# First-layer weights of the list tiles less their last row, the bias in that row's place

## The chip, the cores and the metric

One NeuronCore of one Trainium2 chip runs the kernel, once per execution. The metric is the device time of that execution in microseconds, here the median of three runs. The core has TensorE (PE), VectorE (DVE), ScalarE (ACT), GpSimd (POOL) and SyncE (SP), which each follow a program of their own and meet at semaphores, and 16 DMA engines that they share.

## The reference

`x` is 4 x 512 tokens of 128 features. It goes through four blocks, each on a layer norm of `x` and added to it: causal attention of 16 heads, a mixture of 8 experts (two for each token) with one shared expert, a scan block, and the mixture again with the same weights.

```python
x = x + attn(_layernorm(x), Wq, Wk, Wv, Wo, bo)
x = x + ffn(_layernorm(x), ...)
x = x + scan(_layernorm(x), ...)
x = x + ffn(_layernorm(x), ...)

def ffn(x, ...):                                   # D=128, H=512, E=8, TOP_K=2
    scores = sigmoid(xf @ Wg.T + bg + bias)
    top_scores, top_idx = top_k(scores, 2)         # weights[t, e] = score or 0
    h = gelu(einsum('td,ehd->teh', xf, W1) + b1)
    eo = einsum('teh,edh->ted', h, W2) + b2
    return gelu(xf @ Ws1.T + bs1) @ Ws2.T + bs2 + einsum('ted,te->td', eo, weights)
```

The layer norm has no gain and no offset, so the 128 features of a normed token add to zero.

## The kernel before

Attention works on 32 head pairs (4 batches of 8). For pair n, PE makes scores, DVE takes their row maxima (L1875) and splits each into two 16-bit parts (`split_max`, L1884), PE turns them (L1325), ACT copies them into `max_rows` (L978), and SP loads them as two extra rows of the queries (`place_max`, L623, two loads of 2 x 4 x 128 elements for a pair). PE's second scores of the pair (`scores_T`, L1340) wait for these loads, ACT's exponentials (L955) for those, and the values are weighed with them (L1365). PE runs two pairs ahead with the first scores and no further. POOL rotates queries and keys of batches 1 to 3 (`rope`, L768 to L777); SP places their parts row by row (`place_some`, L603, twelve loads of 128 KB per batch).

SP's queue is written out by hand: for each pair n its two maxima, then placements if n is in `SLOTS_IN`, then from pair 2 on one or two `fill` loads (L628) of 260 KB that write empty rows to DRAM. Between the pairs DVE also finds the largest magnitude of the raw weights `w1` and `w2` in 16 pieces (`find_tops`, L1915, at pairs 2 to 13, w1 first), POOL joins those over the partitions, and from pair 17 on ACT and DVE write the weights as two 16-bit parts, scaled by a power of two (`take_high_weights`, `take_low_weights`). SP then stores w1's parts to DRAM, tile by tile.

The mixture: each token's two rows are scattered into lists by expert in DRAM (`split_rows` L860, L861 and `scatter` L875 on POOL). `map_tiles` on DVE counts the lists and makes the numbers of 39 tiles of 128 rows. In `tiles` every engine then loops over them. For tile s, SP loads the tile's w1 parts and its rows, PE turns the rows (L1601) and multiplies in `up` a bias product (L1607: `bias_rows`, which POOL makes in `bias_table`, by `which`, which `map_tiles` makes with L2099) and twelve products of 128 columns (L1613); ACT applies the gelu (L1155) and writes the high part (L1160), DVE the low part (L2136); PE multiplies in `down` (L1627, L1628), DVE adds the halves (L2144), and POOL scatters the results to DRAM (L884). PE's order is turn(k), up(k - 1), down(k - 3). Afterwards they are gathered and combined. This runs twice, once for each mixture. The shared expert has its own products and its own bias in ACT's gelu.

Features are written in two 16-bit parts as well, scaled by `X_SCALE`, 2 to the 12th; a product takes high by high, low by high and high by low.

```python
                    pe.matmul(ps[:, to, :], bias_rows[0:BIAS_ROWS, :], which[0:BIAS_ROWS, s, :].unsqueeze(2).broadcast_to([BIAS_ROWS, C, P]),
                              start=True, stop=False, skip_group_check=True)
```

Of the kernel before, what the change touches and what calls it, by code (L numbers as in the profile page):

```python
# [14 lines left out]
P = 128  # L15
# [31 lines left out]
TOPS_TO = [0, 0, 0, 1, 2, 4, 5, 6, 8, 9, 10, 12, 13, 14] + [16] * (PAIRS - 13)  # L47
HIGH_FROM, LOW_FROM = 17, 18
# [9 lines left out]
PIECE = X * F // PIECES  # L58
PRODUCTS = [(0, 0), (1, 0), (0, 1)]
# [75 lines left out]
BIAS_ROWS = 3 * E * C  # L135
# [4 lines left out]
MOD_AT = ONES_AT + E  # L140
PART_AT = MOD_AT + C
TOK_AT = PART_AT + 3
# [114 lines left out]
def hybrid_block_kernel(nc, x_in, wqkv_in, wo_in, bo_in, w1_in, b1_in, w2_in, b2_in, wg_in, gate_rows_in,  # L257
                        a_in, bm_in, cm_in, dv_in, wdt_in, conv_in, win_in, win_rows_in, wout_in, b1e_in, grids_in,
                        counts_in,
                        cos_in, sin_in, fold_in, ident_dram, neg_eye_in, mask_qk_in, mask_kq_in, out):  # L260
    with ExitStack() as ctx:
# [36 lines left out]
        bias_rows = sb("bias_rows", [P, P], BF16)  # L298
# [85 lines left out]
        which = part(weighed, 7 * NT, [NT, C], BF16)  # L384
# [28 lines left out]
        bias_tmp = heads_arena[:, 2048:2048 + 2 * P]  # L413
# [6 lines left out]
        bias_parts = k_words[:, 3 * L:3 * L + P].bitcast(BF16).rearrange("p (a f) -> p a f", a=2)  # L420
# [3 lines left out]
        b1e = rope_s[:].rearrange("p t d -> p (t d)")[0:BIAS_ROWS, 0:P]  # L424
# [75 lines left out]
        bias_ready = sem("bias_ready")  # L500
# [91 lines left out]
        def _(sp):  # L592
# [64 lines left out]
            sp.dma_start(b1e, b1e_in).then_inc(late_in, 16)  # L657
# [69 lines left out]
        def _(pool):  # L727
# [12 lines left out]
            nc.gpsimd.memset(bias_rows[:].bitcast(I32), 0)  # L740
# [54 lines left out]
            rope(1)  # L795
            add_bias(2)
# [36 lines left out]
            def bias_table():  # L833

                pool.wait_ge(scales_ready, 1)
                pool.wait_ge(late_in, 80)
                rows = slice(0, BIAS_ROWS)
                scaled, rest = (bias_tmp[rows, i * P:(i + 1) * P] for i in range(2))
                high, low = bias_parts[rows, 0, :], bias_parts[rows, 1, :]
                link(nc.gpsimd.tensor_scalar(scaled, b1e, up_scale[rows], X_SCALE, ALU.mult, ALU.mult))  # L840
                link(nc.gpsimd.tensor_copy(high, scaled))
                link(nc.gpsimd.tensor_tensor(rest, scaled, high, ALU.subtract))
                link(nc.gpsimd.tensor_copy(low, rest))
                link(nc.gpsimd.tensor_tensor(rest, rest, low, ALU.subtract))
                link(nc.gpsimd.tensor_scalar(rest, rest, grids[rows, PART_AT + 2:PART_AT + 3], None, ALU.mult))
                link(nc.gpsimd.tensor_scalar(scaled, low, grids[rows, PART_AT + 1:PART_AT + 2], None, ALU.mult))
                link(nc.gpsimd.tensor_tensor(rest, rest, scaled, ALU.add))
                link(nc.gpsimd.tensor_scalar(scaled, high, grids[rows, PART_AT:PART_AT + 1], None, ALU.mult))
                nc.gpsimd.tensor_tensor(bias_rows[rows, :], rest, scaled, ALU.add).then_inc(bias_ready, 1)

            def split_rows(r, b):
# [42 lines left out]
            bias_table()  # L894
# [375 lines left out]
        def _(pe):  # L1270
# [311 lines left out]
            def tiles(r, expert):  # L1582
# [21 lines left out]
                def up(s):  # L1604
# [795 lines left out]
```

## Time and profile before

| | |
|---|---|
| median of 3 runs | 582.79 us (580.1 to 585.45) |
| the profiled execution's own time | 581.71 us |
| its span, first to last instruction | 579.9 us |
| mean granted TensorE clock | 0.924 of full |
| busy: PE / DVE / ACT / POOL | 494.3 / 440.6 / 334.3 / 270.5 us |
| list tiles, PE's first product to its last | about 297 to 361 and 492 to 556 us |
| DMA | 76.14 MB, mean 131 GB/s |

The profile is of one execution. A row of a timeline gives the start in us, the duration, the engine (SPq is SP's queue of DMA issues), the line and operation, what is written and read, how often, and in brackets the idle time ahead of it and who ended it. `heads_arena` holds the queries and keys of attention, `arena` the raw weights and later the tiles. A row of the stretches gives each engine's busy time, then the granted clock as a share of full, the mean busy share of the 16 DMA engines, and what they moved.

### The profile page before, as it was taken

The page shows a single profiled execution, that of the slowest core. Times are in us where ns is not written, and L with a number is a line of the kernel's source. Part 1 is how long each engine was busy: PE and PEld are TensorE (multiplying, and loading weights), DVE is VectorE, ACT ScalarE, POOL GpSimd, SP SyncE. Part 2 cuts the span into 40 slices and gives each one's busy share as a digit, 9 for nine tenths or more (in the row PEclk, how much of TensorE's full clock was granted, in tenths as well). Part 3 has the DMA queues.
Part 4 walks back from the last instruction along what each step waited for, and adds up shares of the span by engine and source line. Part 5 has one row for each costly group of instructions (what it writes and reads, how often), then busy time and mean ns, then how long its engine had stood idle before and what let it go on. Part 6 is the DMA issues. An engine that isn't in the chain of part 4 may idle for free.

```text
span 579.9 us, 14218 instructions
## 1 busy us (share of the span) xinstructions
PE 494.3 (85%) x4979; PEld 323.5 (56%) x4981; DVE 440.6 (76%) x1162; ACT 334.3 (58%) x509; POOL 270.5 (47%) x247
## 2 busy tenths in 40 slices
PE   7898879987988876968899999679999996999940
PEld 2445446554655545734578888224445653888830
DVE  5659796778688869677549988299899873899846
ACT  1337556553676773156448888054577770888830
POOL 5509560009000006578707667274364672368760
PEclk9989998997999996578899999997999998999995
DMA  4863532432341346011356883599210114796716
GB/s 124 230 263 94 167 103 61 133 91 65 94 130 29 86 123 202 10 42 47 124 160 190 251 264 113 152 225 201 33 38 6 38 47 123 213 292 195 233 48 212
DMA packets 85708, 76.14 MB, mean 131 GB/s; under 512 B 9645, under 2 KB 72614, under 8 KB 85382
## 3 DMA queue, kind: packets, MB, share of 16 engines
q1 hardware_dynamic: 76320, 57.86, 37.3%
q0 software_dynamic: 4544, 9.38, 4.7%
q10 hardware_dynamic: 4774, 7.98, 3.9%
q8 instruction: 42, 0.69, 0.5%
q14 instruction: 28, 0.23, 0.2%
HBM read 37.88 MB, written 30.88 MB: 119 GB/s over the span
## 4 chain that ended last, share of the span: by engine, by line
PE 30%; DVE 8%; issue 4%; POOL 4%; DMA 3%; ACT 2%; SPq 1%; POOLq 0%; DVEq 0%; ACTq 0%
PE ps L1613 9%; PE ps L1627 6%; PE ps L1628 3%; PE ps L1607 3%; POOL rows_dram L875 3%; PE ps L1483 2%; DMA arena<-y_dram 2%; PE ps L1601 1%; DVE x_all L2165 1%; PE ps L1561 1%; DVE x_all L2161 1%; PE ps L1699 1%; PE ps L1689 1%; DMA y_dram<-arena,goes_to 1%; SPq L713 1%
## 5 line engine op out<-in xcount | busy, mean ns | idle before, releaser
L884 POOL DMA_INDIRECT y_dram<-arena,goes_to x78 | 92.4, 1185 | 64.9 <-DVE goes_to L2124 35.3
L1875 DVE TENSOR_REDUCE max_words<-ps 128x2 f32<-128x256 f32 (+3 forms) x128 | 98.1, 818 | 25.6 <-PE ps L1316 25.5
L955 ACT ACTIVATE probs<-ps 128x768 f32<-128x768 f32 (+1 forms) x96 | 81.0, 886 | 47.7 <-PE ps L1345 47.6
L730 POOL TENSOR_TENSOR rstd<-var_eps,minus_half 128x4 f32<-128x4 f32 x16 | 17.5, 1092 | 143.8 <-DVE var_eps L1842 143.8
L875 POOL DMA_INDIRECT rows_dram<-probs,idx x64 | 67.2, 1050 | 24.2 <-issue 18.3
L1155 ACT ACTIVATE arena<-ps,up_back 128x512 f32<-128x512 f32 x78 | 53.5, 686 | 32.4 <-PE ps L1613 32.0
L1613 PE MATMUL ps<-arena 128*128 128x128 f16 x936 | 64.9, 219 | 0.3
L2136 DVE SCALAR_TENSOR_TENSOR probs<-arena,hid_scale,probs 128x512 f16<-128x512 f32 x78 | 58.6, 752 | 8.3 <-ACT probs L1160 4.2
L1613 PEld LDWEIGHTS ps<-arena 128*128 128x128 f16 x936 | 58.7, 98 | 10.1 <-issue 0.9
L1627 PE MATMUL ps<-w,probs 128*128 x312 | 60.1, 273 | 3.3 <-DVE probs L2136 3.1
L1160 ACT ACTIVATE probs<-arena,hid_scale 128x512 f16<-128x512 f32 x78 | 56.3, 722 | 2.5
L1628 PE MATMUL ps<-w,probs 128*128 x312 | 55.8, 219 | 0.0
L1483 PE MATMUL ps<-w,ident_f 128*128 128x512 f16 x144 | 41.5, 410 | 9.0 <-issue 4.5
L1340 PE MATMUL ps<-heads_arena 64*128 64x512 bf16 (+3 forms) x256 | 37.5, 307 | 12.3 <-ACT probs L955 7.5
L1311 PE MATMUL ps<-heads_arena 62*128 62x128 bf16 (+3 forms) x256 | 37.9, 314 | 9.5 <-DVE max_words L1875 7.9
L1365 PE MATMUL ps<-probs,v_tok 128*32 128x256 f32 (+3 forms) x512 | 43.6, 458 | 2.6 <-ACT probs L955 2.6
L2144 DVE TENSOR_REDUCE arena<-ps 128x128 f32<-128x256 f32 x78 | 33.1, 424 | 9.2 <-PE ps L1628 3.1
L1316 PE MATMUL ps<-mask_qk,neg_eye 64*128 64x128 bf16 x512 | 35.5, 223 | 0.0
L1627 PEld LDWEIGHTS ps<-w,probs 128*128 128x128 f16 x312 | 30.5, 98 | 7.7 <-issue 4.9
L1345 PE MATMUL ps<-mask_kq,neg_eye 64*128 64x128 bf16 x512 | 31.8, 219 | 0.0
L1111 ACT ACTIVATE arena<-ps,b,up_back 128x512 f32<-128x512 f32 x32 | 23.1, 770 | 14.8 <-DVE arena L2109 8.3
L1365 PEld LDWEIGHTS ps<-probs,v_tok 128*32 128x32 f32 x512 | 21.4, 113 | 16.8 <-issue 8.1
(242 smaller groups left out, 1049.5 us busy)
## 6 DMA issues: line engine op xcount, KB each, us to landing
arena<-weights_dram SPq DMA_DIRECT2D x78, 256.0 KB
rows_dram<-grids SPq DMA_DIRECT2D x64, 260.0 KB, 4.0
heads_arena<-q_words SPq DMA_DIRECT2D x45, 128.0 KB, 2.4
qk_sb<-rows_dram SPq DMA_DIRECT2D x78, 65.0 KB
arena<-in_w ACTq DMA_DIRECT2D x2, 2304.0 KB
weights_dram<-w SPq DMA_DIRECT2D x2, 1152.0 KB, 8.0
arena<-y_dram SPq DMA_DIRECT2D x16, 128.0 KB, 5.1
arena<-y_dram ACTq DMA_DIRECT2D x16, 128.0 KB, 4.9
```

The lines of the kernel that those rows point to most:

```text
L875: nc.gpsimd.indirect_dma_start(rows_dram[r].ap(), bass.IndirectOffsetOnAxis(ap=idx[:, r, b, t, k:k + 1], axis=0), xrow_words_of(r, b)[:, t ...
L884: nc.gpsimd.indirect_dma_start(y_dram.ap(), bass.IndirectOffsetOnAxis(ap=goes_to[:, n % AT_GO:n % AT_GO + 1], axis=0), y_t[:, n % YT, :], ...
L955: nc.scalar.activation(probs[:, n % 2, :, PROB_AT[u]:PROB_AT[u] + size], ps[:, of:of + 2, 0:size], ACT.Exp).then_inc(slot_free[slot_of(("T ...
L1155: nc.scalar.activation(hid_t[:, n % HT, :], ps[:, of, :], ACT.Gelu, scale=up_back[:]).then_inc(bank_free[of], 1)
L1160: nc.scalar.activation(hid16_t[:, n % HT, 0, :], hid_t[:, n % HT, :], ACT.Identity, scale=hid_scale[:]).then_inc(high_t_ready, 1)
L1365: mm = pe.matmul(ps[group:group + OW, PV_BANK, j * P:L], v_flat[:, at_v:at_v + OW], probs[:, n % 2, h, at[j]:at[j] + L - P * j], start=(p ...
L1483: pe.matmul(ps[:, to, :], ident_f16[:], w1[:, 0, 0, :], start=True, stop=True, skip_group_check=True)
L1613: mm = pe.matmul(ps[:, to, c * P:(c + 1) * P], w1t[:, s % WT, w, c * P:(c + 1) * P], xgT[:, n % GT, v, :], start=False, stop=(v == 1), ski ...
L1627: pe.matmul(halves, hid16_t[:, n % HT, 0, c * P:(c + 1) * P], parts, start=(c == 0), stop=False, skip_group_check=True)
L1628: mm = pe.matmul(halves[:, 0, :], hid16_t[:, n % HT, 1, c * P:(c + 1) * P], parts[:, 0, :], start=False, stop=(c == C - 1), skip_group_che ...
L1875: ins = nc.vector.tensor_reduce(max_words[:, n % 2, :, t], ps[:, of:of + 2, o:o + keys], AX.X, ALU.max)
L2136: nc.vector.scalar_tensor_tensor(hid16_t[:, n % HT, 1, :], hid_t[:, n % HT, :], hid_scale[:], hid16_t[:, n % HT, 0, :], ALU.mult, ALU.subt ...
```

## The change

The features of a token add to zero, so feature 127 is minus the sum of the others, and a weight row 127 can be taken off all others. The change does that on the chip for the eight experts' first layer: SP loads the last row, 4096 numbers, into 127 partitions (`last_w1`, in the place of w1's parts, which are not yet written); POOL subtracts it from the raw weights in two halves. Row 127 of the raw weights then holds the bias, which the host puts there; column 127 of a list row's high part holds `X_SCALE`, of its low part 0 (`set_constants`), and the splits write 127 columns. The shared expert's rows stay as they were. The product of L1607, POOL's `bias_table`, DVE's `which` and the load of the biases are gone. DVE looks for w2's largest magnitude first, and each piece of w1 waits for its half.

```diff
+LAST_W1_IN = 3
+TOPS_OF = [(k, piece) for k in (1, 0) for piece in range(PIECES)]
 ...
-        b1e = rope_s[:].rearrange("p t d -> p (t d)")[0:BIAS_ROWS, 0:P]
+        last_w1 = w1[:].rearrange("p w e f -> p (w e f)").bitcast(F32)[0:D - 1, 0:E * F]
 ...
                 if n in SLOTS_IN:
                     place_some(*SLOTS_IN[n])
+                if n == LAST_W1_IN:
+                    sp.dma_start(last_w1, last_w1_in.broadcast_to([D - 1, E * F])).then_inc(last_w1_loaded, 16)
                 if n == FILLS_FROM:
 ...
-            sp.dma_start(b1e, b1e_in).then_inc(late_in, 16)
 ...
             add_bias(1)
             rope(1)
+            pool.wait_ge(last_w1_loaded, 16)
+            for half in range(2):
+                of = slice(half * E * F // 2, (half + 1) * E * F // 2)
+                raw = arena[0:D - 1, of]
+                nc.gpsimd.tensor_tensor(raw, raw, last_w1[:, of], ALU.subtract).then_inc(less_last, 1)
             add_bias(2)
             rope(2)
 ...
-            def bias_table():
 ...
+            def set_constants(rows):
+
+                nc.gpsimd.memset(rows[:, :, :, D - 1], X_SCALE)
+                link(nc.gpsimd.memset(rows[:, :, :, 2 * D - 1], 0.0))
 ...
-                high, low = (xrow_of(r, b)[:, :, k * D:(k + 1) * D] for k in range(2))
-                link(nc.gpsimd.tensor_copy(high, xf_of(r, b)))
-                nc.gpsimd.tensor_tensor(low, xf_of(r, b), high, ALU.subtract).then_inc(rows_ready, 1)
+                if g == 0:
+                    set_constants(xrow4)
+                high, low = (xrow_of(r, b)[:, :, k * D:(k + 1) * D - 1] for k in range(2))
+                tokens = xf_of(r, b)[:, :, 0:D - 1]
+                link(nc.gpsimd.tensor_copy(high, tokens))
+                nc.gpsimd.tensor_tensor(low, tokens, high, ALU.subtract).then_inc(rows_ready, 1)
 ...
             for b in range(B - 1):
                 split_rows(0, b)
-            bias_table()
+            pool.wait_ge(pv_made, PAIRS)
+            set_constants(xrow)
 ...
                     to = give2(("up", r, s))
-                    pe.matmul(ps[:, to, :], bias_rows[0:BIAS_ROWS, :], which[0:BIAS_ROWS, s, :].unsqueeze(2).broadcast_to([BIAS_ROWS, C, P]),
-                              start=True, stop=False, skip_group_check=True)
 ...
-                            mm = pe.matmul(ps[:, to, c * P:(c + 1) * P], w1t[:, s % WT, w, c * P:(c + 1) * P], xgT[:, n % GT, v, :], start=False, stop=(v == 1), skip_group_check=True)
+                            mm = pe.matmul(ps[:, to, c * P:(c + 1) * P], w1t[:, s % WT, w, c * P:(c + 1) * P], xgT[:, n % GT, v, :], start=((w, v) == (0, 0)), stop=(v == 1), skip_group_check=True)
 ...
-                if n == 0:
+                if (k, piece) == TOPS_OF[0]:
                     dve.wait_ge(ffn_in, 16 * len(ffn_loads))
+                if k == 0:
+                    dve.wait_ge(less_last, 1 if (piece + 1) * PIECE <= E * F // 2 else 2)
 ...
-                for c in range(C):
-                    nc.vector.tensor_scalar(which[:, :, c], expert_of[:], grids[:, MOD_AT + c:MOD_AT + c + 1], None, ALU.is_equal)
 ...
-        "w1": w1.transpose(2, 0, 1),
+        "w1": np.concatenate([w1[:, :, 0:D - 1].transpose(2, 0, 1), np.concatenate([b1[0:E], w1[E:, :, D - 1]], 0)[None]], 0),
 ...
-        "b1e": np.tile(a["L0_ffn_b1"].reshape(E * C, P), (3, 1)),
+        "last_w1": w1[0:E, :, D - 1].reshape(1, E * F),
```

What SP issues from pair 0 on, before (max_rows are the maxima, grids the fills, q_words the placements):

```order
L623 DMA heads_arena<-max_rows 2x4x128 x6
L628 DMA rows_dram<-grids 128x4x130 x2
L623 DMA heads_arena<-max_rows 2x4x128 x2
L628 DMA rows_dram<-grids 128x4x130 x2
L623 DMA heads_arena<-max_rows 2x4x128 x2
L603 DMA heads_arena<-q_words 16x8x512 x6
```

and now:

```order
L619 DMA heads_arena<-max_rows 2x4x128 x6
L624 DMA rows_dram<-grids 128x4x130 x2
L619 DMA heads_arena<-max_rows 2x4x128 x2
L640 DMA w<-in_last_w 127x4096
L624 DMA rows_dram<-grids 128x4x130 x2
L619 DMA heads_arena<-max_rows 2x4x128 x2
L599 DMA heads_arena<-q_words 16x8x512 x6
```

The load of the last row stands behind the maxima of pair 3 and ahead of two fills and the maxima of pair 4.

What POOL does from the end of batch 1's rotation to the next one, before (x_all is the residual, rope_c and q_words belong to the rotation):

```order
L774 TENSOR_TENSOR rope_s<-rope_c,q_words 128x1024
L775 CAST q_words<-rope_s 128x1024
L777 TENSOR_TENSOR q_words<-rope_s,q_words 128x1024
L750 TENSOR_TENSOR x_all<-x_all,bo 128x512
L768 TENSOR_TENSOR rope_c<-q_words,k_words 128x1024
```

and now:

```order
L770 TENSOR_TENSOR rope_s<-rope_c,q_words 128x1024
L771 CAST q_words<-rope_s 128x1024
L773 TENSOR_TENSOR q_words<-rope_s,q_words 128x1024
L796 TENSOR_TENSOR arena<-arena,w 127x2048 x2
L746 TENSOR_TENSOR x_all<-x_all,bo 128x512
L764 TENSOR_TENSOR rope_c<-q_words,k_words 128x1024
```

Two subtractions of 2048 elements a partition stand between the two rotations.

What PE does for one tile in the loop, before (arena holds the tile's w1, weighed the map `which`):

```order
L1601 MATMUL ps<-ident_f,qk_sb 128x128 x2
L1607 MATMUL ps<-weighed,bias_rows 128x512
L1613 MATMUL ps<-arena 128x128 x12
L1627 ISA
L1627 MATMUL ps<-w,probs 128x256
```

and now:

```order
L1592 MATMUL ps<-ident_f,qk_sb 128x128 x2
L1602 MATMUL ps<-arena 128x128 x12
L1616 ISA
L1616 MATMUL ps<-w,probs 128x256
L1617 MATMUL ps<-w,probs 128x128
```

The product of 512 columns is gone from each of 78 tiles, and nothing else moved there.

## Rows read from the trace of the kernel before

**Rows 1.** Chain of waits that ended last, whole span: shares by line.

```profile
by line: PE ps L1613 8.6%; PE ps L1627 5.8%; issue 3.7%; PE ps L1628 2.8%; PE ps L1607 2.7%; POOL rows_dram L875 2.6%; PE ps L1483 2.2%; DMA arena<-y_dram 1.8%; PE ps L1601 1.4%; DVE x_all L2165 1.0%; PE ps L1561 1.0%; DVE x_all L2161 1.0%;
```

**Rows 2.** Busy time by stretch, first round of tiles: end clock, DMA share, GB/s.

```profile
301.00:360.00 59.00, 58.84 (x813) 52.82 (x812) 53.06 (x141) 49.81 (x72) 38.77 (x34) 1.00 0.71 217
```

**Rows 3.** Timeline of PE in the list tiles, 320 to 322 us.

```profile
319.92 0.38 PE L1607 MATMUL ps<-weighed,bias_rows 96*128 96x512 bf16 x1
320.14 0.83 PE L1613 MATMUL ps<-arena 128*128 128x128 f16 x12
...
321.58 0.38 PE L1607 MATMUL ps<-weighed,bias_rows 96*128 96x512 bf16 x1
```

**Rows 4.** Timeline of PE in attention: pair 4's second scores, batch 1's first scores.

```profile
61.18 0.39 PE L1340 MATMUL ps<-heads_arena 64*128 64x512 bf16 x2
...
70.31 0.23 PE L1311 MATMUL ps<-heads_arena 62*128 62x128 bf16 x2
```

**Rows 5.** Timeline of ACT at the start of the list tiles.

```profile
299.74 0.67 ACT L1155 ACTIVATE arena<-ps,up_back 128x512 f32<-128x512 f32 x1
...
301.07 0.67 ACT L1155 ACTIVATE arena<-ps,up_back 128x512 f32<-128x512 f32 x1
```

**Rows 6.** Timeline of DVE at the start of the list tiles.

```profile
301.20 0.75 DVE L2136 SCALAR_TENSOR_TENSOR probs<-arena,hid_scale,probs 128x512 f16<-128x512 f32 x1 [0.25 <-ACT probs L1160]
...
302.53 0.75 DVE L2136 SCALAR_TENSOR_TENSOR probs<-arena,hid_scale,probs 128x512 f16<-128x512 f32 x1
```

**Rows 7.** Timeline of POOL at the end of the first round's tiles.

```profile
365.74 0.97 POOL L884 DMA_INDIRECT y_dram<-arena,goes_to  x1 [0.30 <-issue]
```

**Rows 8.** Timeline of POOL, 0 to 300 us.

```profile
45.78 2.35 POOL L768 TENSOR_TENSOR rope_c<-q_words,k_words 128x1024 f32<-128x1024 f32 x1
...
59.60 1.28 POOL L750 TENSOR_TENSOR x_all<-x_all,bo 128x512 f32<-128x512 f32 x1
...
240.90 1.03 POOL L730 TENSOR_TENSOR rstd<-var_eps,minus_half 128x4 f32<-128x4 f32 x1 [3.08 <-DVE var_eps L1842]
```

**Rows 9.** Timeline of DVE where the tiles are mapped, first and second round.

```profile
276.67 0.71 DVE L2099 TENSOR_SCALAR weighed<-weighed,grids 128x39 bf16<-128x39 f32 x4
...
481.05 0.71 DVE L2099 TENSOR_SCALAR weighed<-weighed,grids 128x39 bf16<-128x39 f32 x4
```

**Rows 10.** Timeline of SP's queue, 29 to 61 us: issues of loads.

```profile
29.80 13.94 SPq L623 DMA_DIRECT2D heads_arena<-max_rows  x6
...
49.77 1.06 SPq L623 DMA_DIRECT2D heads_arena<-max_rows  x2
...
54.40 1.05 SPq L623 DMA_DIRECT2D heads_arena<-max_rows  x2
```

**Rows 11.** DMA queues, 28 to 36 us: packets, MB, share of 16 engines.

```profile
q10 hardware_dynamic: 335, 3.24, 97.8%
```

**Rows 12.** DMA queues, 42.0 to 44.6, then 44 to 47.5 us with its 40 slices.

```profile
q1 hardware_dynamic: 20, 0.00, 0.7%
...
DMA  0000000049999998999999999999951000000000
...
q1 hardware_dynamic: 1066, 0.53, 54.3%
```

**Rows 13.** Waits, 28 to 44 us: us in total, times, longest.

```profile
PEld ps L1340 <- DMA heads_arena<-max_rows: 0.4, 1, 0.4
```

**Rows 14.** Busy time by stretch, 84 to 92 us (columns as in Rows 2).

```profile
84.00:88.00 4.00, 1.95 (x36) 1.01 (x30) 4.00 (x6) 2.02 (x3) 1.18 (x2) 1.00 0.51 140
88.00:92.00 4.00, 3.89 (x35) 2.91 (x39) 2.49 (x8) 1.24 (x3) 0.00 (x0) 0.57 0.00 0
```

**Rows 15.** Timeline of DVE in attention.

```profile
46.29 1.86 DVE L1884 TENSOR_TENSOR max_words<-max_words 128x8 bf16<-128x8 f32 x1
...
63.41 0.17 DVE L1884 TENSOR_TENSOR max_words<-max_words 128x8 bf16<-128x8 f32 x1
...
90.21 0.74 DVE L1915 TENSOR_REDUCE tops_part<-arena 128x1 f32<-128x576 f32 x1
```

More of the change, by code:

```diff
@@ L134 @@
 IN_RANGE = "a tile's expert is a count of at most E, its rows lie below E + 1 lists"
-BIAS_ROWS = 3 * E * C
 S_AT = TILES_OF
@@ L139 @@
 ONES_AT = BASE_AT + E
-MOD_AT = ONES_AT + E
-PART_AT = MOD_AT + C
-TOK_AT = PART_AT + 3
+TOK_AT = ONES_AT + E
 FILL_AT = TOK_AT + B * TT
@@ L257, in hybrid_block_kernel @@
 def hybrid_block_kernel(nc, x_in, wqkv_in, wo_in, bo_in, w1_in, b1_in, w2_in, b2_in, wg_in, gate_rows_in,
-                        a_in, bm_in, cm_in, dv_in, wdt_in, conv_in, win_in, win_rows_in, wout_in, b1e_in, grids_in,
+                        a_in, bm_in, cm_in, dv_in, wdt_in, conv_in, win_in, win_rows_in, wout_in, last_w1_in, grids_in,
                         counts_in,
@@ L297, in hybrid_block_kernel @@
         x_all = sb("x_all", [P, B, TT, D])
-        bias_rows = sb("bias_rows", [P, P], BF16)
         grids = sb("grids", [P, GRIDS])
@@ L383, in hybrid_block_kernel @@
         tile_row, weight_row, tile_expert = (weighed[:, NT * i:NT * (i + 1)].bitcast(I32) for i in range(4, 7))
-        which = part(weighed, 7 * NT, [NT, C], BF16)
         expert_of, tiles_past, first_row, list_end = (weighed[:, NT * i:NT * (i + 1)] for i in range(4))
@@ L412, in hybrid_block_kernel @@
         routeT4 = q_words[0:X, 0:B * L].rearrange("p (a l) -> p a l", a=B)
-        bias_tmp = heads_arena[:, 2048:2048 + 2 * P]
         z_even, z_odd = part(v_flat[:], 0, [2, L]), part(q_words, 0, [2, L])
@@ L499, in hybrid_block_kernel @@
         map_ready = sem("map_ready")
-        bias_ready = sem("bias_ready")
+        last_w1_loaded = sem("last_w1_loaded")
+        less_last = sem("less_last")
         own_high_ready = sem("own_high_ready")
@@ L739, in _ @@
             nc.gpsimd.memset(v_tok[:, :, :, :, 2 * VW + HD:2 * VW + HD + 1], 1.0).then_inc(pads_set, 1)
-            nc.gpsimd.memset(bias_rows[:].bitcast(I32), 0)
             nc.gpsimd.memset(ones[:], 1.0)
@@ L831, in residual @@
                 nc.gpsimd.tensor_tensor(x_all[:, b], x_all[:, b], xsf[:, b], ALU.add).then_inc(residual_ready, 1)
-            def bias_table():
[L835 to L849, printed above, removed]
+            def set_constants(rows):
+                nc.gpsimd.memset(rows[:, :, :, D - 1], X_SCALE)
+                link(nc.gpsimd.memset(rows[:, :, :, 2 * D - 1], 0.0))
             def split_rows(r, b):
@@ L1094, in last_rows_high @@
                 act.wait_ge(scattered[B - 3], 16 * 2 * TT * 2)
-                nc.scalar.copy(xrow_of(1, B - 1)[:, :, 0:D], xf_of(1, B - 1)).then_inc(last_high_ready, 1)
+                nc.scalar.copy(xrow_of(1, B - 1)[:, :, 0:D - 1], xf_of(1, B - 1)[:, :, 0:D - 1]).then_inc(last_high_ready, 1)
             def gates(r, b):
@@ L1491, in scan_constants @@
                 pe.wait_ge(wb_ready, 1)
-                pe.wait_ge(late_in, 80)
+                pe.wait_ge(late_in, 64)
                 for c in range(2):
@@ L1582, in tiles @@
             def tiles(r, expert):
-                pe.wait_ge(bias_ready, 1)
                 to = bank_of(("tr", r, 0))
@@ L1664, in scan_step @@
                 read2(("wa",))
-                pe.wait_ge(late_in, 80)
+                pe.wait_ge(late_in, 64)
                 read2(("sw",))
@@ L2000, in _ @@
                 for piece in range(TOPS_TO[n], TOPS_TO[n + 1]):
-                    find_tops(piece // PIECES, piece % PIECES)
+                    find_tops(*TOPS_OF[piece])
                 if n == 13:
@@ L2051, in last_rows_low @@
                 dve.wait_ge(last_high_ready, 1)
-                high, low = (xrow_of(1, B - 1)[:, :, v * D:(v + 1) * D] for v in range(2))
-                nc.vector.tensor_tensor(low, xf_of(1, B - 1), high, ALU.subtract).then_inc(last_rows_ready, 1)
+                high, low = (xrow_of(1, B - 1)[:, :, v * D:(v + 1) * D - 1] for v in range(2))
+                nc.vector.tensor_tensor(low, xf_of(1, B - 1)[:, :, 0:D - 1], high, ALU.subtract).then_inc(last_rows_ready, 1)
             def place(r, b):
@@ L2178, in direct_weights @@
             def direct_weights():
-                dve.wait_ge(late_in, 80)
+                dve.wait_ge(late_in, 64)
                 nc.vector.tensor_tensor(win_dv, win[:, ED:2 * ED], dv_rows, ALU.mult).then_inc(win_dv_ready, 1)
@@ L2333, in shape_constants @@
     grids[:, ONES_AT:ONES_AT + E] = 1.0
-    for c in range(C):
-        grids[:, MOD_AT + c] = np.where((rows < BIAS_ROWS) & (rows % C == c), rows // C % E, -1)
-    grids[:, PART_AT:PART_AT + 3] = rows[:, None] // (E * C) == np.arange(3)[None, :]
     grids[:, TOK_AT:TOK_AT + B * TT] = SPARE + 2 * (rows[:, None] + P * np.arange(B * TT))
```

1 line of the change is left out of this document (removed).

## The prediction

> **What bounds the kernel now.** I began with the chain of work that ended last [rows 1]: it holds PE's lines of the list tiles, L1613, L1627 and L1628, and among them L1607, the bias product, with 2.7% of the span, 15.7 us. The busy time by stretch [rows 2] says why: in a stretch of 59 us of the first round of list tiles PE is busy 58.84 us at the full granted clock, while VectorE, ScalarE and the DMA engines have room (53 and 50 us, a share of 0.71). The second round reads alike. PE's rows of one tile [rows 3] give its period and the place of the product: L1607 starts at 319.92 and again at 321.58, 1.66 us later; the first product of L1613 follows it at 320.14, so the bias product holds PE for 0.22 us of each tile.
>
> The attention stage ahead of it is bound otherwise: PE, VectorE, ScalarE and short loads hand each other one head pair after the other (L1340 starts pair 4 at 61.18 [rows 4]). Its loads go through SP's queue in a fixed order. There the change puts in a large one.
>
> **The change, part by part.**
>
> *Bias product gone.* 39 tiles twice over lose 0.22 us each where PE is the bound. The first three of each round fall into the ramp, so 36 count: 2 x 36 x 0.22 = 15.8 us, close to the 15.7 of the chain. The period would be 1.44 us, if nobody else needs more. ScalarE started L1155 at 299.74 and 301.07 without a wait: 1.33 us a tile [rows 5]. VectorE went round from L2136 at 301.20 to the next at 302.53, 1.33 too [rows 6]. POOL's last stores take 0.97 and 0.30 ahead of each: 1.27 [rows 7]. DMA's share would be 0.71 x 1.66 / 1.44 = 0.82. So PE stays the bound, with 0.1 us to spare, and I take **-15.8**; if the thin margins cost as much as half of it, -8. At the end POOL's remaining stores come 1.27 apart, not 1.44, behind a faster PE; I give back 0.3 us a round, **+0.6**.
>
> *Table and maps gone.* POOL's table of biases stands ahead of the inverse root of 240.90, for which POOL idles 3.08 us until VectorE's variance comes [rows 8]; its removal is worth nothing, and the new memsets of 16 and 8 elements hide in the same gap. Without the cover they would cost some tenths. VectorE's four comparisons of L2099 take 0.71 us in each round [rows 9], of which some 0.1 lies over the instruction behind. In the second round the numbers that PE waits for follow them, in the first the low parts of the shared expert that ScalarE waits for: **-1.2** for both.
>
> *The rows of features.* POOL, ScalarE and VectorE now write 127 of 128 columns: the same instructions, nothing.
>
> *The new load.* SP issues it right behind the two loads of maxima of pair 3, which end at 50.83, and ahead of everything else; behind it stand two fills, and then the maxima of pair 4 at 54.40 [rows 10], without which PE can't start that pair at 61.18 [rows 4]. It is 127 rows of 16,384 bytes, 2.08 MB. What it costs depends on how many of the 16 DMA engines share it, and no row shows a load of 127 rows. The bounds: the two large weight loads on ScalarE's queue moved 3.24 MB in 97.8% of 8 us of 16 engines [rows 11], 25.9 KB per us and engine. On 16 engines the load is done in 5.0 us, at 57, before anyone asks; on one it takes 80.4 us.
>
> Two rows speak for one engine. Two loads of maxima, each with a target of 2 rows in 8 pieces, left 20 packets [rows 12]: 8 pieces and 2 ends each, if each engine leaves one end. The next stretch confirms that reading: its 1066 packets are one more such load, 10, and two fills of 128 rows in 512 pieces with 16 ends each, 1056. So eight pieces were not dealt out to eight engines: the 2 rows went whole to 2 engines, the 128 rows in equal shares to 16. 127 is prime: it has no equal shares but one. The nearest row is the load of 2 rows, and I take **one engine**.
>
> The Trainium skill (DMA: Bandwidth & Descriptors, "Why a DMA increments its semaphore by 16 and not by 1") states this as a rule: the engines of a transfer are the largest number up to 16 that divides the slowest dimension of both sides, and it names 127 partitions as a case of one engine. No run here has yet shown that case; by the rule the load takes the upper bound, and the sum comes out as below.
>
> The issues of the maxima of pairs 0 to 2 end at 43.74 [rows 10], the fill behind them moves data from the ninth slice of 87.5 ns after 44 on, 44.7 [rows 12]: 1 us. So the load's data starts at 51.8 and ends at 132.2. Every load of SP that uses the same engine stands behind it in the order of issue: first the two fills, 54.3% of 3.5 us or 1.9 us [rows 12], then pair 4's maxima, at 134.3. That small loads do stand behind large ones shows in the first maxima, issued at 29.80 during the weight loads, for which PE's load of L1340 waited at 39 [rows 10, 13]. PE, due at 61.18, is held for 73.1 us, and with it ScalarE and VectorE, who wait for its products, and SP, who waits for their maxima: **+73**. If the blocked engine is not one of the two of the maxima, the twelve placements of the next batch, shared by all 16, are held instead: they end near 139 (12 x 8 KB at 25.9, and a fill), PE wants them at 70.31 for the scores of that batch [rows 4], and the stall is 69.
>
> *PE after the stall.* When PE was half idle in 84 to 88, the granted clock was 0.57 in the next 4 us [rows 14]; after 73 idle us it starts at the lower level again. I take **+2**, bounds 0 and 4.
>
> *The subtraction.* Two instructions of 2048 elements on POOL, behind the second batch's rotation, whose first instruction takes 2.35 us for 1024 elements [rows 8]: 4.7 us each, 9.4 together, once the load has landed, 132 to 142. VectorE's split of the maxima, an instruction of 0.17 us, stood 1.86 us from 46.29 until POOL's 2.35 us instruction of 45.78 ended [rows 8, 15], so it can now be held up to 4.7 us twice. The split of 63.41 [rows 15] falls at 136.5 by the shift, 0.4 us ahead of the first subtraction's end: **+1**, bounds 0 and 5. The rotation of the third batch starts 3 us later against the pairs than before; its deadline is pair 16. VectorE's maxima of w1 now come behind those of w2: the ninth piece, the first that waits for the subtraction, stands at 90.21 [rows 15], 163 after the shift, 20 us behind the subtraction.
>
> *Sum*, on the profiled execution's own 581.7 (its span is 579.9; the median of the runs shown, 582.8, lies 0.2% above, their extremes 580.1 and 585.5): 581.7 - 15.8 + 0.6 - 1.2 + 73 + 2 + 1 = 641.3, say **641 us**.
>
> **The rivals.**
>
> *The load is shared by all engines* (other side). Against it: eight pieces on two engines [rows 12]. For it: every larger load of the kernel does run on all of them [rows 11]. It decides as soon as the load lands before 61 us, that is from nine engines on: 80.4 / 9 = 8.9. Then nothing waits for it, POOL subtracts from 59.6 to 69.0, and the time is 581.7 - 15.8 + 0.6 - 1.2 + 1 = 566.
>
> *A few engines*, three or four: 20 to 27 us of load, PE held 13 to 20, and what the tiles give is used up: 580 to 588.
>
> *One engine, and the tiles do not go faster*, because ScalarE's and VectorE's waits for each other take the 0.1 us margins: the stall stands alone, 641 + 8 to 641 + 15, 649 to 656. For it speak the four instructions of VectorE that add to 1.67 us if their records are simply added; against it that its turn without waits was 1.33 [rows 6].
>
> **How the numbers follow.** One engine with faster tiles 0.82 (641 us), one engine without them 0.04, a few engines 0.04, all engines 0.10. The main case alone: the load at 26.6 instead of 25.9 KB per us or a stall only at the placements takes 2 to 6 us off, the clock and the split 3 at most; slower, they add 2 and 4, half-lost tiles 8. I take 630 to 653, which holds that case and part of the second, 0.82 or a little more. A measurement of this kernel can tell about 1%, 6 us, from no change. Faster by over 1%: the shared load, 0.10. Within 1%: most of a few engines, 0.03. Slower: 0.87.
>
> **What would show it.** Right: a stretch from 52 to 132 in which the DMA share is about 0.06 and 26 GB/s; PE idle there, with L1340 waiting for the loads of maxima; POOL's first subtraction at 132; tiles 1.44 us apart; the table's 3 us gap larger on POOL and unused. Wrong: POOL's subtraction at 59.6 and no pause of PE says that the load was shared, and the forecast falls whole; a pause that ends well before 130 puts it on more engines than one; tiles at 1.66 show another bound there.

## The result, and the profile after

The changed kernel takes 650.35 us (median, 645.64 to 654.1) against 584.46 us for the kernel before in the same runs: 1.1125 times as long, 95% interval 1.108 to 1.1169. Ratios leave out slow runs, which are over 1.5% above the fastest of the same kernel, and medians do not, so the two can differ, as they do most in e9 below. The forecast was 641, with a range of 630 to 653. The profiled execution took 652.66 us, with a span of 650.5; the one before had 581.71 and 579.9, so the two traces stand 70.6 us apart.

The page of the profile after shows it at once, in its 40 slices of 16.3 us each: the fifth to the eighth digit of PE are zeros, the granted clock falls to 0.5 in them, and DMA is nearly idle too.

```profile
PE   7777000077887898876869899887899999699860
...
PEclk9999555569999799997679899998689989899995
DMA  3950010053334151245011578829930001478836
```

The waits of 55 to 150 us (total, times, longest) name who stood still and for what. ScalarE waits for PE, PE for the loads of maxima, POOL for the new load:

```profile
ACT probs L947 <- PE ps L1337: 75.7, 3, 73.2
...
PE ps L1332 <- DMA heads_arena<-max_rows: 71.9, 1, 71.9
POOL arena L796 <- DMA w<-in_last_w: 71.1, 1, 71.1
```

SP's timeline tells why the loads of maxima are late. Behind the new load (L640, issued in 0.43 us) SP takes 33.5 us to issue two fills, and 43.1 for the next two loads of maxima. In the kernel before, a pair of fills at this place took 0.95 us and a pair of maxima 1.05 [rows 10]. So SP itself stood behind the load, and not only the transfers that it had issued. Of the kernel before:

```profile
50.87 0.95 SPq L628 DMA_DIRECT2D rows_dram<-grids  x2
```

and of the changed kernel:

```profile
50.94 1.05 SPq L619 DMA_DIRECT2D heads_arena<-max_rows  x2
52.03 0.43 SPq L640 DMA_DIRECT2D w<-in_last_w  x1
52.51 33.48 SPq L624 DMA_DIRECT2D rows_dram<-grids  x2
86.03 43.13 SPq L619 DMA_DIRECT2D heads_arena<-max_rows  x2
```

The DMA queues between 100 and 130 us: 0.82 MB in 30 us, 27 GB/s, and SP's queue fills 6.4% of 16 engines. One engine of 16 is 6.25%.

```profile
DMA packets 60, 0.82 MB, mean 27 GB/s; under 512 B 10, under 2 KB 10, under 8 KB 10
## 3 DMA queue, kind: packets, MB, share of 16 engines
q1 hardware_dynamic: 60, 0.82, 6.4%
```

Then three engines go on together (timelines of PE, POOL and VectorE). PE starts pair 4 at 134.31, where it was 61.18 before [rows 4]; POOL begins the subtraction at 131.85; and VectorE's split of the maxima, L1873, usually short, stands 3.68 us until the subtraction ends at 140.82.

```profile
134.31 0.61 PE L1332 MATMUL ps<-heads_arena 64*128 64x512 bf16 x2 [71.89 <-DMA heads_arena<-max_rows]
...
131.85 8.97 POOL L796 TENSOR_TENSOR arena<-arena,w 127x2048 f32<-127x2048 f32 x2 [71.14 <-DMA w<-in_last_w]
...
137.17 3.68 DVE L1873 TENSOR_TENSOR max_words<-max_words 128x8 bf16<-128x8 f32 x1
```

In the list tiles PE's rows now come 1.44 us apart (396.63, 398.08, 399.52), but not everywhere. Around tile 26 there are pauses that the trace puts down to nobody ("issue"):

```profile
396.63 0.83 PE L1602 MATMUL ps<-arena 128*128 128x128 f16 x12
...
398.08 0.83 PE L1602 MATMUL ps<-arena 128*128 128x128 f16 x12
...
407.63 0.83 PE L1602 MATMUL ps<-arena 128*128 128x128 f16 x12 [0.74 <-issue]
410.21 0.83 PE L1602 MATMUL ps<-arena 128*128 128x128 f16 x12 [0.98 <-issue]
412.30 0.83 PE L1602 MATMUL ps<-arena 128*128 128x128 f16 x12 [0.49 <-issue]
```

SP's queue at that place has a hole of 3.0 us, from the end of the issue of 404.15 to that of 407.50, and another of 3.1 us ends at 403.07. There SP reads the numbers of the next 13 tiles, 13 per hole, into its registers (first those of the rows, then those of the weights); such instructions are not shown as rows. Each round has four such holes for 13 numbers, two at tile 13 and two at tile 26. In this trace six of the eight last 3.0 to 3.3 us, but the second one at tile 13 only 1.2 and 1.3 us; that of the first round is the hole between the first two rows below.

```profile
383.05 0.89 SPq L684 DMA_DIRECT2D qk_sb<-rows_dram  x1
385.12 0.33 SPq L676 DMA_DIRECT2D arena<-weights_dram  x1
...
403.07 0.33 SPq L684 DMA_DIRECT2D qk_sb<-rows_dram  x1
403.58 0.33 SPq L676 DMA_DIRECT2D arena<-weights_dram  x1
404.15 0.33 SPq L684 DMA_DIRECT2D qk_sb<-rows_dram  x1
407.50 0.33 SPq L676 DMA_DIRECT2D arena<-weights_dram  x1
408.07 0.33 SPq L684 DMA_DIRECT2D qk_sb<-rows_dram  x1
```

PE's rows of the line of twelve products say how much the tiles gained (for each round the shortest, median and longest duration in ns, then the first and last start). Of the kernel before:

```profile
L1613 PE MATMUL ps<-arena x468: 216/219/220, 297.5 to 360.8; 128*128 128x128 f16 x156
...
L1613 PE MATMUL ps<-arena x468: 216/219/220, 492.0 to 555.3; 128*128 128x128 f16 x156
```

and of the changed kernel:

```profile
L1602 PE MATMUL ps<-arena x468: 216/219/219, 370.6 to 429.1; 128*128 128x128 f16 x156
...
L1602 PE MATMUL ps<-arena x468: 216/219/314, 564.2 to 625.6; 128*128 128x128 f16 x156
```

These starts divide each span. "Between" is from the last product of the first round to the first of the second; "rounds" is the sum of both. All from one profiled execution of each kernel, the experiments below included:

| kernel | first product | round 1 | between | round 2 | tail | rounds | span |
|---|---|---|---|---|---|---|---|
| before | 297.5 | 63.3 | 131.2 | 63.3 | 24.6 | 126.6 | 579.9 |
| changed | 370.6 | 58.4 | 135.1 | 61.5 | 24.9 | 119.9 | 650.5 |
| e1, 128 rows | 298.6 | 58.4 | 129.6 | 59.5 | 24.7 | 117.9 | 570.8 |
| e2, load alone | 369.2 | 63.3 | 131.5 | 64.0 | 25.1 | 127.2 | 653.0 |
| e3, 124 rows | 321.0 | 57.5 | 130.8 | 59.9 | 25.2 | 117.4 | 594.3 |
| e4, other queue | 368.3 | 58.3 | 131.6 | 61.8 | 24.7 | 120.1 | 644.6 |
| e5, e1 and groups of 5 | 302.0 | 60.9 | 129.1 | 62.5 | 24.1 | 123.4 | 578.6 |
| e6, before and groups of 5 | 295.0 | 63.4 | 131.6 | 63.2 | 24.8 | 126.6 | 577.9 |
| e7, e5 and a product | 298.5 | 63.1 | 133.9 | 63.5 | 24.1 | 126.6 | 583.1 |
| e8, e5 and one number | 299.7 | 56.0 | 134.6 | 58.5 | 23.2 | 114.5 | 572.0 |
| e9, e1 and one number | 300.0 | 58.3 | 131.2 | 58.9 | 24.7 | 117.2 | 573.0 |
| e10, before, numbers twice | 296.2 | 73.6 | 134.5 | 76.2 | 24.7 | 149.8 | 605.2 |

Before to changed: +73.1 up to the first product, -4.9 and -1.8 in the rounds, +3.9 between them, +0.3 behind: 70.6 us.

### The profile page after: what moved, and what is told of

The parts are those of the page before. It is cut to its first block and busy times, and to the rows that moved or that the text cites. A ratio compares the mean times of both kernels' runs of the same rounds, so it can differ in the third digit from the quotient of the medians.

```text
span 650.5 us, 14046 instructions
## 1 busy us (share of the span) xinstructions
PE 481.4 (74%) x4901; PEld 316.5 (49%) x4903; DVE 437.8 (67%) x1154; ACT 334.0 (51%) x509; POOL 268.2 (41%) x242
## 5 line engine op out<-in xcount | busy, mean ns | idle before, releaser
L875 POOL DMA_INDIRECT y_dram<-arena,goes_to x78 | 87.5, 1122 | 61.8 <-DVE goes_to L2113 31.8
L1332 PE MATMUL ps<-heads_arena 64*128 64x512 bf16 (+3 forms) x256 | 38.9, 316 | 85.5 <-DMA heads_arena<-max_rows 73.5
L1147 ACT ACTIVATE arena<-ps,up_back 128x512 f32<-128x512 f32 x78 | 53.5, 686 | 24.6 <-PE ps L1602 23.4
L1332 PEld LDWEIGHTS ps<-heads_arena 64*128 64x128 bf16 x256 | 12.8, 96 | 98.8 <-issue 78.6
L1602 PEld LDWEIGHTS ps<-arena 128*128 128x128 f16 x936 | 55.7, 98 | 9.0 <-issue 8.9
L2133 DVE TENSOR_REDUCE arena<-ps 128x128 f32<-128x256 f32 x78 | 32.7, 419 | 9.0 <-PE ps L1617 9.0
L796 POOL TENSOR_TENSOR arena<-arena,w 127x2048 f32<-127x2048 f32 x2 | 9.0, 4507 | 71.1 <-DMA w<-in_last_w 71.1
```

The source lines that it names most:

```text
L875: nc.gpsimd.indirect_dma_start(y_dram.ap(), bass.IndirectOffsetOnAxis(ap=goes_to[:, n % AT_GO:n % AT_GO + 1], axis=0), y_t[:, n % YT, :], ...
L1147: nc.scalar.activation(hid_t[:, n % HT, :], ps[:, of, :], ACT.Gelu, scale=up_back[:]).then_inc(bank_free[of], 1)
L1332: pe.matmul(ps[:, to + h, o:o + size], kT[rows, a % 2, p, j * P:(j + 1) * P], q1T[rows, a % 2, p, j * P:L], start=True, stop=False)
```

## The experiments

**e1: the load with 128 rows.**

```diff
-last_w1 = w1[...].bitcast(F32)[0:D - 1, 0:E * F]
+last_w1 = w1[...].bitcast(F32)[:, 0:E * F]
-sp.dma_start(last_w1, last_w1_in.broadcast_to([D - 1, E * F]))
+sp.dma_start(last_w1, last_w1_in.broadcast_to([P, E * F]))
-nc.gpsimd.tensor_tensor(raw, raw, last_w1[:, of], ALU.subtract)
+nc.gpsimd.tensor_tensor(raw, raw, last_w1[0:D - 1, of], ALU.subtract)
```

> The changed kernel with one edit: the load of the broadcast row writes 128 partitions instead of 127 (the subtraction still takes 127). Theory, the load stood on one DMA engine because 127 rows have no equal shares: 128 rows go to 16 engines, the load is done about 5 us after its issue, PE does not wait at pair 4 (61 us), and the 73.1 us between the two traces at that place are gone: 652.7 - 73.1 = about 579.5, 0.99 to 1.00 of the kernel before; the rest of what the tiles should give stays lost in this run. Rival, the wait at pair 4 comes from the place in SP's order or from the subtraction behind the load, whatever the engines: about 650, 1.11. Second rival, POOL's subtraction at 59 to 69 us now holds VectorE and costs as much as it hid before: up to 5 us more than the theory, 585.

579.46 us, 0.9919 of the kernel before (0.9878 to 0.996): the one row more gives the stall back but for 1.5 us, which PE still waits for the maxima of pair 4. In its list of DMA issues (KB, us from issue to landing) the load lands after 9.9 us, not 5. SP's queue then kept the 16 engines busy for 94.8% of 10 us and moved 2.88 MB, more than the load's 2.1: the load shares them with the fills and placements issued behind it.

```profile
w<-in_last_w SPq DMA_DIRECT2D x1, 2048.0 KB, 9.9
...
63.56 0.39 PE L1332 MATMUL ps<-heads_arena 64*128 64x512 bf16 x2 [1.50 <-DMA heads_arena<-max_rows]
```

So all else in the change, together, is a gain of 0.4 to 1.2%, and not the 2.7% that the forecast counted for it. The trace is of the fastest of its ten executions, 573.06 us.

**e2: the load alone in the kernel before.**

```diff
+                if n == LAST_W1_IN:
+                    sp.dma_start(last_w1, last_w1_in.broadcast_to([D - 1, E * F])).then_inc(last_w1_loaded, 16)
                 if n == FILLS_FROM:
...
                     act.wait_ge(scales_ready, 1)
+                    act.wait_ge(last_w1_loaded, 16)
```

> The kernel before with the load of 127 rows alone, at the same place of SP's queue into the same bytes; no subtraction, bias product, table and maps as before (the data loaded is not used). Theory, the load alone makes the stall: 581.7 + 73.1 = 654.8, between 653 and 659 with a lower clock behind the stall, 1.12 to 1.13 of the kernel before; PE waits some 72 us at pair 4 for the loads of maxima. Rival, the new order of VectorE's maxima or the subtraction has a part in it: the stall is shorter than 65 us or the time below 648.

659.38 us, 1.1339 (1.1277 to 1.14), a little above the range of 653 to 659 and 1.12 to 1.13, and the same wait to the tenth:

```profile
PE ps L1346 <- DMA heads_arena<-max_rows: 71.9, 1, 71.9
```

The load makes the stall without any help from the subtraction or from VectorE's new order.

**e3: 124 rows and 3 rows.**

```diff
-sp.dma_start(last_w1, last_w1_in.broadcast_to([D - 1, E * F])).then_inc(last_w1_loaded, 16)
+for of in (slice(0, 124), slice(124, D - 1)):
+    sp.dma_start(last_w1[of], last_w1_in.broadcast_to([of.stop - of.start, E * F])).then_inc(last_w1_loaded, 16)
```

> The changed kernel with the load in two: 124 rows and then 3. If the number of engines is the largest up to 16 that divides the rows, 124 = 4 x 31 goes to 4 engines and 3 rows to 3: 31 x 16 KB at 25.9 KB per us take 19.6 us, from 51.8 to 71.4, the 3 rows, the fills and the maxima of pair 4 behind it to about 74.5, PE is held 13 us instead of 73: 579.5 + 13 = 592, 1.01 to 1.03 of the kernel before. Rival, every row count that is no multiple of 16 goes to one engine: 78 us of load, a stall of 71 to 73 us, about 650, 1.11. Second rival, odd counts alone are special and 124 rows are shared by all: about 580, 1.00.

598.02 us, 1.0292 (1.0227 to 1.0357). The stretches show 4 engines of 16, a share of 0.25 (the last three numbers are clock, DMA share and GB/s), and PE's wait for the maxima is 20.4 us:

```profile
64.00:68.00 4.00, 0.00 (x0) 0.00 (x0) 0.00 (x0) 0.00 (x0) 0.00 (x0) 0.58 0.25 82
68.00:72.00 4.00, 0.00 (x0) 0.00 (x0) 0.00 (x0) 0.00 (x0) 0.00 (x0) 0.50 0.25 82
...
PE ps L1333 <- DMA heads_arena<-max_rows: 20.4, 1, 20.4
```

124 = 4 x 31 runs on 4 engines, as its largest divisor up to 16 says; neither rival's time came out. The Trainium skill's rule (DMA: Bandwidth & Descriptors, "Why a DMA increments its semaphore by 16 and not by 1") is thereby seen at 127, 124 and 128 rows. My 13 us of stall were too few: 82 GB/s on 4 engines are 20.5 KB per us and engine, not the 25.9 of the forecast, 27 GB/s on one engine.

**e4: the load on ScalarE's queue.**

```diff
-                if n == LAST_W1_IN:
-                    sp.dma_start(last_w1, ...).then_inc(last_w1_loaded, 16)
...
                     copy_max(n + 1)
+                if n + 1 == LAST_W1_IN:
+                    nc.scalar.dma_start(last_w1, ...).then_inc(last_w1_loaded, 16)
...
             pool.wait_ge(last_w1_loaded, 16)
+            pool.wait_ge(ffn_in, 16 * len(ffn_loads))
```

The last line is a wait for the raw weights, which the order in SP's queue gave before.

> The changed kernel with the load of 127 rows issued on ScalarE's queue, behind its copy of the maxima of pair 3, so at the same time as before but no longer ahead of SP's loads in their queue. Theory A, what held PE was the order of one queue on one engine, and an engine serves the rings of two queues by turns: PE does not wait at pair 4; the load still takes 80 us to about 132, POOL subtracts from then on, and VectorE's ninth piece of maxima (90.2 us in the trace before), the first that needs the first half, waits for 136.4, with all behind it: about 46 us in place of 73, 652.7 - 73.1 + 46 = 626, 1.06 to 1.09 of the kernel before. Theory B, the engine works the load off ahead of all that comes later, whatever the queue: the stall at pair 4 stays some 72 us and the time 650, 1.11.

646.38 us, 1.1105 (1.1018 to 1.1191): the time that theory B gave, but not by its stall of 72 us at pair 4. PE waits for maxima three times, 5.3 us at pair 4, then 40.6 and 14.9. SP still takes 25.2 us for six placements, 15.0 for a fill, 21.7 for two loads of maxima:

```profile
59.76 25.21 SPq L599 DMA_DIRECT2D heads_arena<-q_words  x6
85.02 14.98 SPq L624 DMA_DIRECT2D rows_dram<-grids  x1
100.03 21.69 SPq L619 DMA_DIRECT2D heads_arena<-max_rows  x2
...
PE ps L1333 <- DMA heads_arena<-max_rows: 60.8, 3, 40.6
```

The DMA queues of 90 to 98 us show the turns that theory A spoke of:

```profile
q10 hardware_dynamic: 13, 0.21, 6.2%
q1 hardware_dynamic: 12, 0.01, 0.3%
```

13 packets of ScalarE's queue and 12 of SP's in 8 us: the shared engine seems to take one of each in turn, so that each small packet of SP waits for a row of 16 KB, about 0.62 us. A fill leaves 32 such pieces on each of 16 engines (512 / 16 [rows 12]), 20 us on this one by that count. Theory A had the turns and left out that price; another queue did not free the engine.

**e5: e1, and SP reads its numbers in groups of 5.**

```diff
-GROUPS = (0, 4, 13, 26, NT)
+GROUPS = (0, 4, 9, 14, 19, 24, 29, 34, NT)
```

> The load with 128 rows, and SP reads the list numbers into its registers in groups of 5 tiles instead of 9 and 13. In the changed kernel's trace PE's pauses in the list tiles (0.5 to 1.4 us each, 3 us in all in the first round, 5.6 in the second) follow two register loads of 13 numbers of 2.8 us each that SP makes at tiles 13 and 26 with only one tile's loads between them. Theory, these bunched register loads cost the pauses: with groups of 5 (about 1.1 us each) PE goes on at 1.44 us a tile, 7 us less than with 128 rows alone: 579.5 - 7 = 572, 0.975 to 0.985 of the kernel before. Rival, the pauses are transfers that come late because the DMA engines are at 0.8: the pauses stay, 0.99 to 1.00. Second rival, SP as a whole is too slow for 1.44 us: pauses spread over all tiles, 0.985 to 0.995.

574.81 us, 0.9849 (0.9806 to 0.9892), against 0.9919 for e1; the intervals still touch, and 0.9849 lies where the theory's range ends and the second rival's begins. So the time decides nothing between them. The one profile, of the slowest of the six executions (580.77 us), shows rounds that are no shorter than e1's (123.4 us against 117.9), with PE's pauses still there, now spread: in that execution bunching was not the whole cause, and the second rival, SP as a whole, fits better. One pause, and SP's rows ahead of it, where a single issue stood 1.95 us:

```profile
522.19 0.83 PE L1602 MATMUL ps<-arena 128*128 128x128 f16 x12 [1.79 <-issue]
...
517.75 0.33 SPq L676 DMA_DIRECT2D arena<-weights_dram  x1
518.31 0.33 SPq L684 DMA_DIRECT2D qk_sb<-rows_dram  x1
518.83 1.95 SPq L676 DMA_DIRECT2D arena<-weights_dram  x1
521.01 0.33 SPq L684 DMA_DIRECT2D qk_sb<-rows_dram  x1
```

**e6: the kernel before with groups of 5** (the same line of the diff).

> The kernel before with groups of 5 alone. At 1.66 us a tile PE waited 0.16 us in the first round behind the same register loads and not at all in the second, so every theory of them expects no change: 0.997 to 1.003. A gain of over 0.5% would say that they cost the kernel before something too, and that the gain of the other run isn't due to the shorter tiles.

582.71 us, 0.9984 (0.9956 to 1.0012): no change. At 1.66 us a tile the bunching of the register loads costs nothing.

**e7: e5 with a product of 512 columns put back.**

```diff
                     read2(("tr", r, s))
+                    pe.matmul(ps[:, to, :], ident_f16[:], w1[:, 0, 0, :], start=True, stop=True, skip_group_check=True)
                     for c in range(C):
```

> The load with 128 rows, groups of 5, and a product of 512 columns put back ahead of the twelve of each tile (its sums are thrown away: the next product starts the bank anew). Theory, the bias product costs PE 0.22 us of each tile where PE is the bound: tiles 1.66 us apart, 2 x 36 x 0.22 = 15.8 us more than without it, 572 + 16 = 588, 1.00 to 1.01 of the kernel before. Rival, other engines hold the tiles near 1.6 anyway: less than 8 us more.

587.89 us, 1.0063 (1.0033 to 1.0092), as the theory said; 13.1 us more than e5, of the 15.8 computed. The rounds are 126.6 us again, as before the change, and PE's pauses of "issue" are gone but for one of 0.3 us. So what holds the tiles shows only under a shorter tile. The run shows one thing more: with rounds as long as before, it is still 0.3 to 0.9% slower than the kernel before, about 3.7 us. In its trace 1.0 of that lies ahead of the first product and 2.7 between the rounds, where the clock was 0.91. The rest of the change, with the load of 128 rows, is thus no gain outside the tiles; why it costs was not tried.

**e8: e5 and one number per tile instead of two.**

```diff
-nc.vector.tensor_scalar(weight_row[:], expert_of[:], float(P), None, ALU.mult)
-nc.vector.tensor_copy(tile_row[:], first_row[:]).then_inc(map_ready, 1)
+nc.vector.scalar_tensor_tensor(tile_row[:], expert_of[:], float(ROW_BITS), first_row[:], ALU.mult, ALU.add).then_inc(map_ready, 1)
...
+for v in numbers(tile_row[0:1, s:end], E * ROW_BITS + ROWS - P):
+    weights_at.append(... (v >> 15) * P ...)
+    rows_at.append(... v & (ROW_BITS - 1) ...)
```

> The load with 128 rows, groups of 5, and one number per list tile instead of two: expert times 32768 plus row, taken apart again in SP's registers. In the run with groups of 5 alone PE still paused, 3.5 us in the first round and 6 in the second, and SP stood there hardly a moment without work: from 500.3 to 534.5 us it issued the loads of 19 tiles, 1.80 us a tile: 1.09 for the two issues, 0.44 for two register loads of 1.1 us per 5 tiles, the rest in single issues that stood 1.7 to 2.3 us instead of 0.33. Theory, SP is the bound once PE needs 1.44 us a tile: with half the register loads it needs about 1.6, the pauses shrink to less than half, 574.8 - 5 = 570, 0.974 to 0.981 of the kernel before. Rival, the transfers themselves are late at a DMA share of 0.8, SP only reflects it: no change, 0.985.

573.85 us, 0.9829 (0.9779 to 0.9879). In the trace the rounds are the shortest of all, 114.5 us, 12.1 less than before. In the first, "issue" holds the twelve products for 1.0 us in all, in the second for 3.9. Of the first:

```profile
L1598 PE MATMUL ps<-arena x468: 216/219/219, 299.7 to 355.7; 128*128 128x128 f16 x156
its engine sat idle before it (us, times) until:
  issue: 1.0, 3
```

The time lies between the theory's range and the rival's 0.985 and decides nothing by itself; the trace speaks against the rival, as the first round, with the same transfers at a DMA share of 0.81, took 56.0 us, where 36 x 0.22 us off the 63.3 before would be 55.4. The median shows little of the shorter rounds beside e5; the stretch between the rounds took 134.6 us in this execution, 5.5 more than in e5's. Of the versions tried this one has the lowest time, though it can't be told from e5, and it beats the kernel before by 1.2 to 2.2%.

**e9: e1 and one number per tile, groups as before** (both diffs above, without that of the groups).

> The load with 128 rows and one number per list tile, in the groups of 4, 9, 13 and 13 of the kernel before. Theory, SP's work per tile counts and not how it is bunched, as long as one register load (2.8 us) stays below SP's lead of some 7 tiles: as with groups of 5, 570, 0.974 to 0.981. Rival, bunching counts too: pauses at tiles 13 and 26 stay, 573 to 576, 0.981 to 0.986.

579.11 us, 0.9834 (0.9754 to 0.9915): the ratio lies in the rival's range, and the interval covers both, so the time can't decide. The pauses at tile 26 are back in its trace (0.99 and 0.94 us), and its rounds, 117.2 us, are hardly shorter than e1's 117.9 with twice the numbers. That speaks for the rival: a long register load hurts even when there are half as many.

**e10: the kernel before, numbers read twice.**

```diff
-return nc.values_load_multi_w_load_instructions(of, ...)[1]
+first, again = (nc.values_load_multi_w_load_instructions(of, ...)[1] for _ in range(2))
+return [(a + b) >> 1 for a, b in zip(first, again)]
```

> The kernel before, bias product and all, with each of SP's register loads of list numbers made twice (the mean of both is used). Theory, SP's work per tile decides as soon as it is longer than PE's: 1.09 us for the two issues and 2 x 0.44 for the numbers make 1.97 against PE's 1.66, and PE, which hardly waited, now pauses for weights and rows behind tiles 13 and 26: 6 to 10 us in each round, both rounds together 139 to 147 us from the first to the last product instead of 126.6, 1.02 to 1.04 of the kernel before. Rival, SP's register loads don't matter and the pauses in the changed kernel come from the transfers: only the first loads of each round come later, under 3 us in all, 1.000 to 1.005.

608.49 us, 1.038 (1.0277 to 1.0482), the rounds 149.8 us, a little more than expected. Here the pauses are so long that the trace names what was missing: PE's line of twelve waits 32.7 us, 19 times, for the loads of weights, once for 4.96.

```profile
  DMA arena<-weights_dram: 32.7, 19
...
347.87 1.46 PE L1614 MATMUL ps<-arena 128*128 128x128 f16 x12 [4.96 <-DMA arena<-weights_dram]
...
338.96 0.33 SPq L688 DMA_DIRECT2D qk_sb<-rows_dram  x1
345.16 0.33 SPq L680 DMA_DIRECT2D arena<-weights_dram  x1
```

SP's hole is 5.9 us here, 3.0 in the changed kernel. PE's tiles are those of the kernel before; only SP's register work was added, and it now sets their pace.

## Why the forecast was right, and where it was not

**One engine: right.** The load ran on one engine, from 52 to 131 us; e2 shows that the load alone makes the stall, and e1 and e3 tie the number of engines to the row count. The share of 6.4% and 27 GB/s are the 0.06 and 26 that the forecast named.

**The stall: right; that it is right to the tenth is luck.** Pair 4 was forecast for 134.3 and started at 134.31; +73.1 in place of +73. The load landed by 131.85, where POOL started, 0.4 us ahead of the forecast, and what stood behind it took about 0.4 us more. What I had not seen is that SP, too, gets stuck in issuing (33.5 and 43.1 us), so everything else of its queue stood with it. By the start of pair 4 it cost nothing more. Its place in SP's order was only half of the reason: e4 shows that the same load on the other queue costs nearly as much.

**Clock and subtraction, +2 and +1: not seen in the sum.** The clock did start at 0.5 behind the stall, and L1873 did stand 3.68 us behind POOL's subtraction, as in the working. But between pair 4 and the first list tile the traces are 73.1 us apart at both ends: those losses were given back, or lie under the spread of the first product among kernels that are alike up to there (297.5 and 295.0 in the kernel before and e6). The 1.2 us of L2099 can't be read for the same reason.

**The list tiles, -15.8: mis-sized; measured -6.7 (-4.9 and -1.8).** This is the step that failed. "So PE stays the bound, with 0.1 us to spare" compared PE's 1.44 us with ScalarE's, VectorE's and POOL's work and with DMA's share, and left out SP. SP has no busy time in the profile, but its rows can be added: in the steady part a pair of issues takes 1.09 us, and the holes of 3.0 and 3.1 us at tile 26, for 13 tiles, less the 0.2 that lies between any two issues, are 0.44 more: 1.53 us a tile without any of the long issues. With all four holes of the first round, the short one among them, it is 1.46. Both are below 1.66 and above 1.44. The Trainium skill (Runtime: NRT & Kernel Launch, "Instruction fetch mechanics") puts the loads of registers that the runtime adds to a kernel at about 0.2 us a register. The six long holes agree with that, 2.8 us and more for 13 numbers; the two short ones, 1.0 and 1.1 us for 13, do not. e10 shows that SP's work decides once it is long enough, from the side of the kernel before; e7 that what holds the tiles needs the shorter tile to be felt; in e8, with half the numbers in groups of 5, the rounds' gain was 12.1 us, in e9, with half the numbers in the long groups, it was only 9.4, and in e1, with all of them, 8.7. That SP set the pace in the changed kernel itself is argued from its rows and these runs; how much of the loss is SP's work as a whole and how much the length of its holes, and what the single issues of 1.4 to 2.3 us are, stays open. My bound for half-lost tiles, -8, was too mild by 1.3 us.

**Between the rounds, 0: measured +3.9.** Of the change only the columns that POOL and the others leave out and the missing L2099 lie there. The granted clock of that stretch was 0.95 before; of the changed kernel:

```profile
429.00:439.00 10.00, 7.89 (x53) 4.02 (x50) 2.70 (x6) 1.72 (x3) 5.67 (x6) 1.00 0.16 51
439.00:564.00 125.00, 111.08 (x493) 55.31 (x492) 97.40 (x303) 67.70 (x109) 64.80 (x64) 0.91 0.44 95
```

In e1 and e5, with the same code there, it was 0.96 and the stretch took 129.6 and 129.1 us; in e8 0.90 and 134.6; and in e10, with the code of the kernel before, 0.90 and 134.5. So it goes with the clock of the one execution and not with the edit; why the clock differs was not tried.

The sum, then: forecast were 59.6 us more than before, of them 75.4 up to the first product (73, 2 and 1, less half of L2099's 1.2). 2.3 less came there, the tiles gave 9.1 less, the stretch between them took 3.9, and 0.3 is left for the rest: 70.6. So the stall brought the time into the range; the 3 us for clock and subtraction, which did not show, made up for part of what the tiles missed.

**The rivals:** load shared by all engines (566) didn't happen, and e1 shows that its 566 would have been wrong as well, 579, in part by the same tile term: its rounds gained 8.7 of the 15.8 us. A few engines (580 to 588) was priced too low: in e3, on four, PE was held 20.4 us and the time was 598. One engine with tiles no faster (649 to 656) has the time that came, 650.35, in its range, so the time alone does not decide between it and the main case. Its reason did not show: the tiles run 1.44 us apart, and of the pauses ahead of the twelve products only 0.4 and 0.3 us are put down to VectorE.

## What to carry to other kernels

Count the rows of a load before anything else: 127 rows took 80 us on one engine, 128 rows 10 us. Such a load blocked what was queued behind it, and in e4, on another queue, it made each small packet on its engine wait for one of its large ones. When a loop's bound is made shorter, add up SP's work per turn as well, register loads included: it isn't in the busy times.

## What the runs showed of the hardware that I had not expected

- An engine served two queues packet by packet, 13 to 12 in 8 us, though their sizes were 16 KB and 520 bytes.
- A broadcast row read by 16 engines at once, with fills and placements beside it, took 9.9 us for 2.1 MB; on 4 engines it moved 20.5 KB per us and engine, on one 27.
- SP took 43.1 us to issue two loads of maxima, and 33.5 for two fills, while the one engine was busy.
- SP's reading of 13 numbers into registers left holes of 3.0 to 3.3 us in its queue, two of them only 1.2 and 1.3.
- Stretches with the same code took 129 to 135 us, with granted clocks of 0.96 to 0.90.
